# A fused decoder step, with its matmul jobs in another order and the mean square moved to a job of its own

### What does this kernel compute?

```python
def step(h, inp):                       # sublayer 1: a selective scan, 1024 channels, 16 states
    d_l, b_l, c_l, x_l = inp
    h = jnp.exp(d_l[:, :, None] * A) * h + (d_l * x_l)[:, :, None] * b_l[:, None, :]
    return h, jnp.einsum('ben,bn->be', h, c_l)
...
rn = resid * jax.lax.rsqrt(jnp.mean(resid * resid, -1, keepdims=True) + EPS) * norm_w
skip, x_in = rn @ skip_w.T, rn @ in_w.T
x = silu(causal_conv(x_in))             # 4 taps
delta = softplus(x @ wd1.T @ wd2.T + wd2_b)
y = (scan(step) + x * W_D) * silu(skip)
attn = resid + y @ out_w.T
...
x = layernorm(x + attn)
x = layernorm(x + wkv(time_decay, time_first, x, ctx))        # sublayer 2: a weighted running mean
x = layernorm(x + (silu(x @ Wg.T) * (x @ Wu.T)) @ Wd.T)       # sublayer 3: 512 -> 1408 -> 512
```

### What was edited?

The list of jobs has another order. `mean23` stands between the two output projections; `in 0` and `in 1` follow each other, and `mean` and `var23` stand between `in 1` and `in 2`; `dl 0` stands behind `up 3`. The job `var_rms` is split: `var` stays where it was, with four matmuls, and `rms` (the mean square of the input) stands behind `down 0`, for the sequence two ahead. ScalarE copies that mean square out of PSUM, and VectorE's refinement reads the copy. Several of the slot offsets are changed: the convolution adds on GpSimd (9 to 10), the softplus steps (`GAP_DVE` 7 to 8, `BEND_ACT` 9 to 11, `SOFT_POOL` 13 to 15, `SOFT_SP` 11 to 13), the squares and one SiLU. On ScalarE the steps of the second sublayer are taken up ahead of the SiLUs of the same slot.

```diff
@@ -40,26 +40,26 @@
 
 
 
-JOBS = [("out", 0, 16, -1), ("sk", 3, 8, 0), ("out", 1, 16, -1), ("dl", 2, 2, 0), ("mean23", 0, 8, -2),
-        ("in", 0, 8, 1), ("mean", 0, 4, -1), ("in", 1, 8, 1), ("in", 2, 8, 1), ("var23", 0, 8, -2),
-        ("sk", 0, 8, 1), ("in", 3, 8, 1), ("dl", 3, 2, 0), ("var_rms", 0, 8, -1), ("gate", 0, 8, -2),
+JOBS = [("out", 0, 16, -1), ("sk", 3, 8, 0), ("mean23", 0, 8, -2), ("out", 1, 16, -1), ("dl", 2, 2, 0),
+        ("in", 0, 8, 1), ("in", 1, 8, 1), ("mean", 0, 4, -1), ("var23", 0, 8, -2), ("in", 2, 8, 1),
+        ("sk", 0, 8, 1), ("in", 3, 8, 1), ("dl", 3, 2, 0), ("var", 0, 4, -1), ("gate", 0, 8, -2),
         ("gate", 1, 8, -2), ("gate", 2, 8, -2), ("gate", 3, 8, -2), ("gate", 4, 8, -2), ("gate", 5, 4, -2),
         ("sk", 1, 8, 1), ("up", 0, 8, -2), ("up", 1, 8, -2), ("proj", 0, 16, 1), ("up", 2, 8, -2),
-        ("dl", 0, 2, 1), ("up", 3, 8, -2), ("up", 4, 8, -2), ("up", 5, 4, -2), ("down", 0, 22, -2),
-        ("dl", 1, 2, 1), ("sk", 2, 8, 1), ("down", 1, 22, -2)]
+        ("up", 3, 8, -2), ("dl", 0, 2, 1), ("up", 4, 8, -2), ("up", 5, 4, -2), ("down", 0, 22, -2),
+        ("rms", 0, 4, 2), ("dl", 1, 2, 1), ("sk", 2, 8, 1), ("down", 1, 22, -2)]
 BANKS = 3
 TOTAL = sum(n for _, _, n, _ in JOBS)
 PER = {"dl": QN, "mean": 1, "out": 2, "in": 4, "sk": 4, "proj": 1,
-       "mean23": 1, "var23": 1, "var_rms": 1, "gate": 6, "up": 6, "down": 2}
+       "mean23": 1, "var23": 1, "var": 1, "rms": 1, "gate": 6, "up": 6, "down": 2}
 
 
 SUMS = {"mean": ("mean", 0, 0), "mean2": ("mean23", 0, 0), "mean3": ("mean23", 1, 1),
-        "var": ("var_rms", 0, 0), "rms": ("var_rms", 1, -3), "var2": ("var23", 0, 0), "var3": ("var23", 1, 1)}
-LOW, HIGH = {"var_rms": -3}, {"mean23": B + 1, "var23": B + 1}
+        "var": ("var", 0, 0), "rms": ("rms", 0, 0), "var2": ("var23", 0, 0), "var3": ("var23", 1, 1)}
+HIGH = {"mean23": B + 1, "var23": B + 1}
 
 
 def runs(name, b):
-    return LOW.get(name, 0) <= b < HIGH.get(name, B)
+    return 0 <= b < HIGH.get(name, B)
 
 
 def parts(name, b):
@@ -140,12 +140,12 @@
 
 
 BY_DVE, BY_ACT, BY_POOL = 3, 5, 10
-CONV_POOL, REFINE = 9, 7
-SOFT_ACT, GAP_DVE, BEND_ACT, SOFT_POOL, SOFT_SP = 5, 7, 9, 13, 11
+CONV_POOL, REFINE = 10, 7
+SOFT_ACT, GAP_DVE, BEND_ACT, SOFT_POOL, SOFT_SP = 5, 8, 11, 15, 13
 SQ_ACT, X_DVE = 6, 6
-SQ_A, SQ_1 = 22 - 2 * SLOTS, 23 + SLOTS
+SQ_A, SQ_1 = END["rms", 0] - 8, END["mean", 0] + 6
 RN_POOL = END["sk", 3] + 5 - SLOTS
-SILU_G = END["sk", 3] + 5
+SILU_G = END["sk", 3] + 6
 SILU_F = END["gate", 5] + 6
 SILU_X = SILU_F - 3 * SLOTS
 WKV = (END["var", 0] + X_DVE + 1, END["var", 0] + X_DVE + 19)
@@ -216,7 +216,7 @@
 
         sq_a = sb("sq_a", [P, DC, L])
         sq_b = sb("sq_b", [P, DC, L])
-        ln_a = sb("ln_a", [P, L])
+        ms_a = sb("ms_a", [P, L])
         rstd_a = sb("rstd_a", [P, 1, L])
         rstd = {n: sb("rstd_" + n, [P, 1, L]) for n in ("var", "var2", "var3")}
 
...
@@ -276,7 +276,7 @@
         def summed(part, b):
 
             job, _, ahead = SUMS[part]
-            return full[job], b + ahead - LOW.get(job, 0) + 1
+            return full[job], at(b + ahead, 1)
 
         def chunks(idx):
 
@@ -462,10 +462,12 @@
                 act.wait_ge(*summed("rms", b))
                 if b > 0:
                     act.wait_ge(s["rn"], at(b - 1, 1))
-                nc.scalar.activation(ln_a[:], sum_ps("rms", b), ACT.Ln, bias=eps[:, 0:1],
-                                     scale=2.0 ** -DOWN).then_inc(s["ln_a"], 1)
-                act.wait_ge(s["ln_a"], at(b, 1))
-                nc.scalar.activation(rstd_a[:, 0], ln_a[:], ACT.Exp, bias=eps[:, 1:2],
+                r = rstd_a[:, 0]
+                nc.scalar.activation(ms_a[:], sum_ps("rms", b), ACT.Identity)
+                nc.scalar.activation(r, sum_ps("rms", b), ACT.Ln, bias=eps[:, 0:1],
+                                     scale=2.0 ** -DOWN).then_inc(s["ms_a"], 1)
+                act.wait_ge(s["ms_a"], at(b, 1))
+                nc.scalar.activation(r, r, ACT.Exp, bias=eps[:, 1:2],
                                      scale=-0.5).then_inc(s["rstd_a"], 1)
 
             def square(b, mean, var, sq, last):
...
@@ -694,13 +696,12 @@
             def refine(b):
 
                 dve.wait_ge(s["rstd_a"], at(b, 1))
-                dve.wait_ge(*summed("rms", b))
                 r = rstd_a[:, 0]
-                stt(ln_a[:], sum_ps("rms", b), EPS, r, ALU.add, ALU.mult).then_inc(s["rms_read"], 1)
+                stt(ms_a[:], ms_a[:], EPS, r, ALU.add, ALU.mult).then_inc(s["rms_read"], 1)
                 dve.wait_ge(s["rms_read"], at(b, 1))
-                stt(ln_a[:], ln_a[:], -0.5, r, ALU.mult, ALU.mult).then_inc(s["half_r"], 1)
+                stt(ms_a[:], ms_a[:], -0.5, r, ALU.mult, ALU.mult).then_inc(s["half_r"], 1)
                 dve.wait_ge(s["half_r"], at(b, 1))
-                stt(r, ln_a[:], 1.5, r, ALU.add, ALU.mult).then_inc(s["refined"], 1)
+                stt(r, ms_a[:], 1.5, r, ALU.add, ALU.mult).then_inc(s["refined"], 1)
 
             def residual(b, j):
                 if j == 0:
```

More of the change, by code:

```diff
@@ L239, in build @@
         job_ps = [pb(f"job_ps{m}", [P, QC, L]) for m in range(BANKS)]
-        names = ("weights zero_id const neg_exp neg_ready dec_exp decay_ready xa_in sqa xn ln_a rstd_a "
+        names = ("weights zero_id const neg_exp neg_ready dec_exp decay_ready xa_in sqa xn ms_a rstd_a "
                  "rms_read half_r refined rn conv "
@@ L264, in bank_free @@
             if parts(name, b):
-                return [((center | lnd | {"rms": s["rms_read"]})[part], at(pb_, 1)) for part, _, pb_ in parts(name, b)]
+                return [((center | lnd | {"rms": s["ms_a"]})[part], at(pb_, 1)) for part, _, pb_ in parts(name, b)]
             sem_read, per, each = {
@@ L602, in _ @@
                             leave_gate(b, idx)
+                    for h in range(2):
+                        for part in range(2):
+                            b = batch_at(i, k, WKV[h] + 6 + 2 * part)
+                            if b is not None:
+                                bend(b, h, part)
+                            b = batch_at(i, k, WKV[h] + 7 + 2 * part)
+                            if b is not None:
+                                exps(b, h, part)
+                        b = batch_at(i, k, WKV[h] + 13)
+                        if b is not None:
+                            reciprocal(b, h)
                     b = batch_at(i, k, SILU_G)
@@ L619, in _ @@
                         leave_proj(b)
[L620 to L630, removed]
         @block.vector
```

### Where does the old version spend its time?

The page is one execution under the profiler, slowest core; times in us unless marked ns, Lnnn a source line. Parts: engine busy times, 40 slices in busy tenths (PEclk is TensorE's granted clock), DMA queues, the critical chain, the costliest instruction groups (busy, mean ns, idle before and its releaser), DMA issues. The chain is left out here.

```text
span 3177.6 us, 34139 instructions
## 1 busy us (share of the span) xinstructions
PE 2775.6 (87%) x11264; PEld 1851.2 (58%) x11264; DVE 2541.0 (80%) x1914; ACT 1928.4 (61%) x4169; POOL 2030.8 (64%) x1065
## 2 busy tenths in 40 slices
PE   5658578989899998989989898999989999998988
PEld 4325245656666565666656566665656666664677
DVE  1687987979789797978979798897979789799731
ACT  4656567566656756666675666667566666756231
POOL 3767676675757677576766758677775767766310
PEclk9778689999999999999999999999999999998999
DMA  3544243534335353443535344353534435353232
GB/s 113 148 146 156 93 132 104 166 103 136 120 118 153 112 166 97 136 126 111 156 115 158 105 137 123 113 155 117 166 97 134 122 114 149 119 153 102 80 120 96
DMA packets 174880, 402.41 MB, mean 127 GB/s; under 512 B 22000, under 2 KB 88304, under 8 KB 174704
## 3 DMA queue, kind: packets, MB, share of 16 engines
q1 hardware_dynamic: 174704, 400.23, 42.6%
HBM read 315.60 MB, written 17.56 MB: 105 GB/s over the span
## 5 line engine op out<-in xcount | busy, mean ns | idle before, releaser
L883 POOL TENSOR_TENSOR u<-dx,bcs 128x1024 f32<-128x1024 f32 x512 | 1280.4, 2506 | 621.7 <-DVE ah_ps L671 605.2
L671 DVE TENSOR_TENSOR_SCAN ah_ps<-ah_ps,u 128x1024 f32<-128x1024 f32 x512 | 1171.2, 2287 | 287.4 <-ACT ah_ps L422 285.5
L422 ACT ACTIVATE ah_ps<-delta,neg_a 128x256 f32<-128x256 f32 x2048 | 876.3, 473 | 562.4 <-DVE hc L662 561.7
L984 PE MATMUL job_ps<-xs,ring 128*128 128x256 f32 x2816 | 692.8, 399 | 77.9 <-DVE ln_a L665 43.2
L984 PEld LDWEIGHTS job_ps<-xs,ring 128*128 128x128 f32 x2816 | 539.4, 197 | 291.5 <-issue 212.9
L1079 PE MATMUL y_ps<-hc,pick 128*64 128x512 f32 x2048 | 592.2, 659 | 93.5 <-DVE hc L662 93.3
L662 DVE TENSOR_TENSOR hc<-ah_ps,bcs 128x1024 f32<-128x1024 f32 x512 | 622.8, 1216 | 10.7
L984 PE MATMUL job_ps<-rn,ring 128*128 128x256 f32 x2048 | 518.3, 402 | 67.2 <-issue 62.3
L984 PEld LDWEIGHTS job_ps<-rn,ring 128*128 128x128 f32 x2048 | 395.8, 199 | 234.7 <-issue 176.0
L984 PE MATMUL job_ps<-h_sb,ring 128*128 128x256 f32 x1408 | 342.5, 394 | 42.1 <-DVE h_sb L665 42.0
L984 PEld LDWEIGHTS job_ps<-h_sb,ring 128*128 128x128 f32 x1408 | 265.9, 195 | 150.2 <-issue 63.3
(11 more groups left out here) (102 smaller groups left out, 2890.8 us busy)
## 6 DMA issues: line engine op xcount, KB each, us to landing
ring<-ffn_d SPq DMA_DIRECT2D x224, 512.0 KB, 3.5
ring<-in_blocks SPq DMA_DIRECT2D x208, 512.0 KB, 4.2
bcs<-bc_d SPq DMA_DIRECT2D x128, 256.0 KB, 4.0
dx<-v_sb SPq DMA_DIRECT2D x256, 128.0 KB, 2.4
delta<-e_sb SPq DMA_DIRECT2D x256, 127.5 KB, 2.4
ring<-ffn_d SPq DMA_DIRECT2D x32, 384.0 KB, 3.8
xa<-in_x SPq DMA_DIRECT2D x16, 512.0 KB, 3.5
h_sb<-in_ffn SPq DMA_DIRECT2D x16, 512.0 KB, 5.0
```

Source lines behind the costliest of these rows:

```text
L422: ins = nc.scalar.activation(ah_ps[k // 2 % 2][:, g], delta[:, q % 2, g], ACT.Exp, scale=neg_a[:, G * q + g, m:m + 1])
L671: nc.vector.tensor_tensor_scan(ah, ah, flat(u[:, v % DEEP]), 0.0, ALU.mult, ALU.add).then_inc(s["scan"], 1)
L883: nc.gpsimd.tensor_tensor(out_, a, b_, op).then_inc(s_out, 1)
L984: return nc.tensor.matmul(to, lhs, rhs, start=(k == 0), stop=(k == n - 1))
```

### What were the times without the change?

| | us |
|---|---|
| time, median of three executions | 3168.15 (3167.36 to 3168.92) |
| time of the profiled execution | 3179.47 |
| its span | 3177.6 |
| TensorE matmul busy | 2775.6 (87%) |
| VectorE busy | 2541.0 (80%) |
| ScalarE busy | 1928.4 (61%) |
| GpSimd busy | 2030.8 (64%) |
| TensorE busy in the stretch from 1450 to 1750 us | 280.10 of 300 |
| VectorE busy in the same stretch | 258.11 of 300 |
| TensorE idle ahead of its matmuls into the job banks, released by VectorE's reads `ln_a` | 43.2 |
| ScalarE idle ahead of the softplus bend (L448), released by VectorE's `l_sb` | 165.0 |

### What was predicted before the run?

The prediction took TensorE to set the pace: 3.4 us of mean square wait, about 1.5 us of slow matmuls and 1 us net were totalled as about 5 us in some fifteen iterations, 75 us, giving 3095 us, range 3030 to 3172.

### What happened to the run time?

Run time went up by 2.1%.

The changed kernel takes 3238.55 us (median of four executions, 3237.35 to 3239.32) against 3168.53 us for the kernel before, four executions too: a ratio of 1.0206, with a 95% interval from 1.0191 to 1.0222. It is slower by 2.1%, 70 us. The profiled execution spans 3237.2 us against 3177.6.

The account below looks back on a forecast made before the run.

Parts of the forecast that it names:

- 75 us that were forecast for the whole: Whole kernel: about 5 us less in each of some fifteen iterations, 75 us less in all, so 3095 us.
- 4.4 us a sequence from waits: TensorE's bank waits: 3.4 us for the mean square's read, plus 1 us net around input projections and gate 0.
- 1.5 us from slow matmuls: Gate projection records running slowly after the wait for var_rms's bank: about 1.5 us to be won an iteration.
- In the middle of the run TensorE sets the pace.: Mid-run: TensorE, busy 280.10 of 300 us against VectorE's 258.11, bounds the kernel; its waits and slow matmuls can be won.
- The wait for the mean square goes: Gate projection waiting for VectorE's refinement to read var_rms's bank: 3.4 us of wait and about 1.5 us of slow matmuls go.
- the terms 3.4, 1.5 and 1: Savings in us an iteration: mean square wait 3.4, slow matmuls about 1.5, input projection bank less gate 0's wait 1 net.
- ScalarE comes to `in 0` sooner: Input projections: later bend and moved squares let ScalarE read in 0 sooner, easing a 2.81 us wait; 1 us net counted.
- `gate 0` waits up to 1.9 us more than its 2.10: Gate 0 comes four matmuls closer to in 3, adding up to 1.9 us to its 2.10 us wait.
- The way to the slower side: ScalarE stalls the scan's decay factors, gate 0 waits 5 us more, about 3200 us; slower by over 0.2% had 0.15.

### Why was the prediction wrong?

The main cause: between the up projections and the end of a scan, VectorE and not TensorE sets the pace, and the change put work and delay into just that stretch. TensorE's first output projection needs `yg`, the last gating multiply, which stands behind everything that VectorE has in its order. Before the change TensorE waited 1.5 us a sequence for it; after, 7.0 us, and over eight sequences that growth, 43.9 us, is as large as that of all of TensorE's idle time, 44.5 us. VectorE's stretch from the gate product that `up 4` waits for to `yg` took 45.6 us before and 54.1 us after. In the variants of the changed kernel the time follows this stretch, read over seven or eight sequences: 46 to 47 us where the kernel took 3092 us, 49 to 51 us at 3147 and 3155 us, 51 to 54 us at 3195 us, 53 to 56 us in all that took 3228 to 3241 us. Two parts of the change did it.

- **The last steps of the softplus of `dl 0` came too late: 91 us (2.9%).** These are VectorE's gap, ScalarE's bend, GpSimd's products and the copies of `delta` and `dx`. `dl 0` was moved behind `up 3` and the offsets were raised, so GpSimd's products went from slot 59 to slot 62. With only those last steps two slots earlier, and all else as changed, the kernel took 3147.5 us in place of 3238.6. With the old place of `dl 0` and only those steps two slots late, it took 3228.1 us. VectorE's stretch up to `yg` was 54.05 us with the late steps and 49.46 us with the early ones: partly (1.25 us less waiting) because with the late steps ScalarE waited 5.18 us for the copies of `dx`, so that a scan waited for its decay factors, and mostly (3.1 us) because three VectorE instructions fell beside longer pieces of GpSimd's work and ended only 0.55 us after it had ended.
- **The refinement stood in the same stretch: 1.3% to 2.2%.** Its three instructions take 5.4 us on VectorE there, and 1.3 us behind the gating multiply, where GpSimd is idle. Moved there alone they made the kernel 44 us (1.3%) faster, and 2.2% faster once `dl 0` was back ahead of `up 3`. Put back beside the variance, at their old slot, they brought only 7 us (3231.1 us); that edit also made `dl 0` a slot later, and the two were not parted.

With `dl 0` back and the refinement later the kernel took 3092.5 us, 2.7% or 83 us less than the kernel before beside it (3175.8 us), near the 75 us that were forecast for the whole. That is luck in part. The forecast had 4.4 us a sequence from waits and 1.5 us from slow matmuls; over eight sequences TensorE's idle time fell from 119.2 to 105.4 us, 1.7 us a sequence, and its busy time from 1365.8 to 1339.0 us, 3.4 us a sequence, with a granted clock of 0.98 in place of 0.96.

Point by point:

- *"In the middle of the run TensorE sets the pace."* This is the step that failed. It was read from shares of a 300 us stretch, 280 us for TensorE and 258 us for VectorE. Over one sequence VectorE sets the pace from the up projections to `yg`; that TensorE sets it elsewhere was not tested. The wait for `yg` was the place to read that, and its 12.0 us over eight sequences were left out of the sum: the forecast put nothing there, and 55.9 us were measured.
- *The wait for the mean square goes (3.4 us a sequence, and 1.5 us of slow matmuls).* It went: 26.8 us of such waits before, none after. The slow matmuls come to 1.9 us in the rows (3.75 us for eight records, sixteen take 3.72), and the terms 3.4, 1.5 and 1 add up to 5.9 us and not to the 5 us that were used; neither changes the outcome. What went unpriced was where its reader would stand: the refinement was counted as neither moved nor longer. It moved by 31 slots, and its first instruction, which read PSUM in 0.40 us, now reads the copy and takes 1.4 to 1.6 us.
- *ScalarE comes to `in 0` sooner.* Right: the waits of 2.81 and 1.42 us in the input projections are gone in the sequence shown.
- *`gate 0` waits up to 1.9 us more than its 2.10.* Too small: 6.5 us. With the mean square beside the variance again, four matmuls more ahead of it, it waited 4.9 us, so those matmuls would explain about 1.6 us. The rest comes with ScalarE's late reading of `in 3`, ahead of which it waited 3.86 us for copies of `dx` and 2.04 us for the convolution on GpSimd; which offset makes that was not tried.
- *The way to the slower side* (`gate 0` waits 5 us more, 3200 us). `gate 0` did wait 4.4 us more, but that did not make the loss, which came by way of `yg`; a wait of 5.3 us there is left in the kernel that took 3092.5 us.

A second theory fell. After the change `up 5` waits for the bank of `up 3`, 3.25 to 4.94 us a sequence, which looked like the reason as soon as moving `dl 0` back took 83 us off. But with the wait still at 4.94 us and the softplus steps early the kernel took 3147.5 us, and without the wait but with the steps late 3228.1 us. With the steps alike, the wait made at most 0.4%, slower in one pair of kernels (1.0206 against 1.0165) and faster in the other (0.9915 against 0.9954). TensorE would otherwise wait later, for `yg`.

Three things stay open. Setting the softplus offsets of all four `dl` jobs back gave 3240.7 us: `dl 0` was then early, but the gap of `dl 1` came into the stretch and VectorE's 54.2 us stayed; which of the other three jobs does it was not tried. And moving `dl 0` late in the kernel before cost nothing (3163.6 against 3176.6 us beside it), at slot 61 and without the refinement there; whether the slot or the free room saves it was not parted. Third, the other parts of the change, such as ScalarE's order and the offsets of the squares and the convolution, were not undone one by one.

### What carries over to other kernels?

Where engines walk in fixed orders, read the pace stretch by stretch: follow each result that another engine waits for back along its own engine, and count as cost whatever a change puts ahead of it there, though the engine has idle time elsewhere. A large wait need not be the one that matters: here a wait of 4.9 us made 0.4% at most, and the one that had been 1.5 us decided. And a constant that means "so many slots behind that job" moves its work when the job moves, so after a reordering list where each step now falls.

### What did the runs show of the hardware?

VectorE's float32 instructions with two SBUF inputs did not run beside GpSimd's here; those of 128x512 ended a fixed time behind them. GpSimd's timeline in the changed kernel:

```profile
1526.42 2.36 POOL L884 TENSOR_TENSOR u<-dx,bcs 128x1024 f32<-128x1024 f32 x1 [2.54 <-DVE ah_ps L673]
1531.62 3.18 POOL L884 TENSOR_TENSOR u<-dx,bcs 128x1024 f32<-128x1024 f32 x1 [2.84 <-DVE ah_ps L673]
```

These two end at 1528.78 and 1534.80, and the `u` at 1544.93 ends at 1547.28. VectorE's `l_sb` (1.82 us), `pp_den` (1.67 us) and `e_num` (2.62 us) were begun during them and end at 1529.34, 1535.36 and 1547.83, 0.55 to 0.56 us behind each. From 800 to 2300 us the timeline of the changed kernel lists singly 107 such instructions of 128x512, without a PSUM input, that began during one of GpSimd's: all ended 0.54 to 0.56 us behind it. The 17 with GpSimd idle took 0.67 to 0.68 us. The 16 that began 0.1 to 0.2 us ahead of GpSimd's took 0.67 us, and GpSimd's `u` then took some 2.7 us in place of 2.36. Where GpSimd had no instruction, from 1486.14 to 1489.52 us in the kernel whose last softplus steps of `dl 0` come two slots earlier, `l_sb` took 0.68 us. So it is the place beside GpSimd that makes such an instruction short or long here, by 1 us or more, and a shift of two slots can decide it. The Trainium skill, "GPSIMD Engine Reference", section Specifications, says that GpSimd's SBUF interfaces are shared with VectorE, with contention for VectorE instructions with two SBUF inputs; the trace agrees, with the numbers above.

A wait of TensorE can be paid twice. After waiting 6.49 us for `yg`, the granted clock from 1563.4 to 1566.3 us was 0.50, 1.2 GHz, and the next 18 records took 6.86 us. After waiting 1.68 us, with those steps two slots earlier, it was 1.00, 2.4 GHz, and 18 records took 4.15 us. A wait of a given length does not always do that: ahead of `up 4` TensorE waited 2.78 us in the changed kernel and 2.79 us with the early steps, with a granted clock of 1.00 over the 27 us before in both, and then ran at 0.68 in the one (16 records in 5.38 us) and at 1.00 in the other (3.69 us). Why was not found.
